# A one-layer fp32 decoder: first tiles normalised one by one, a norm ahead of the W2 splits, and more products in three fp32r parts

**Trace summary.** One profiled execution on the slowest core, in us unless ns is written; L12 is line 12 of the kernel. 1 busy time (PEld: TensorE's weight loads), 2 busy tenths in 40 slices (PEclk: granted clock), 3 DMA queues, 4 the chain that ended last, 5 costly groups with the idle time before them and its releaser, 6 DMA issues.

```text
span 151.9 us, 3241 instructions
## 1 busy us (share of the span) xinstructions
PE 146.9 (97%) x1099; PEld 124.7 (82%) x1099; DVE 105.4 (69%) x269; ACT 86.0 (57%) x247; POOL 93.6 (62%) x149
## 2 busy tenths in 40 slices
PE   6999999999999999999999799999999999999993
PEld 6874867768577896796978679989999999999993
DVE  0558895885956557889698667558555889867813
ACT  3119667575936537698568418569742564446540
POOL 1444988789696771759819831685751545756740
PEclk9999999999999999999999999999999999999999
DMA  4999440279300000000000000210000000401001
GB/s 120 233 256 346 88 132 10 69 205 324 103 0 0 4 0 0 0 0 6 0 0 0 4 0 2 60 46 4 0 4 0 0 0 5 189 20 37 4 0 37
DMA packets 15968, 8.77 MB, mean 58 GB/s; under 512 B 7320, under 2 KB 14672, under 8 KB 15952
## 3 DMA queue, kind: packets, MB, share of 16 engines
q1 hardware_dynamic: 15680, 8.44, 20.5%
q10 hardware_dynamic: 272, 0.13, 0.3%
HBM read 8.29 MB, written 0.28 MB: 56 GB/s over the span
## 4 chain that ended last, share of the span: by engine, by line
PE 92%; DVE 4%; ACT 1%; POOL 1%; issue 1%; POOLq 0%
PE bank L696 10%; PE bank L682 10%; PE bank L719 9%; PE bank L894 8%; PE bank L705 8%; PE bank L839 5%; PE bank L664 5%; PE bank L841 5%; PE bank L840 5%; PE bank L735 4%; PE bank L860 3%; PE bank L623 3%; PE bank L862 3%; PE bank L861 3%; PE bank L797 2%; PE bank L787 2%
## 5 line engine op out<-in xcount | busy, mean ns | idle before, releaser
L374 POOL TENSOR_SCALAR probs<-probs,rden 128x256 f32<-128x256 f32 x64 | 29.7, 482 | 17.4 <-DVE rden L1047 17.3
L520 ACT ACTIVATE probs<-bank,nmax 128x256 f32<-128x256 f32 x64 | 29.4, 481 | 11.8 <-DVE nmax L1042 11.8
L570 ACT ACTIVATE hid<-bank,b1s 128x256 f32<-128x256 f32 x64 | 25.2, 477 | 16.8 <-PE bank L841 16.8
L528 ACT ACTIVATE probsT<-bank 128x512 f32<-128x512 f32 x32 | 16.5, 600 | 12.8 <-PE bank L705 12.8
L1042 DVE TENSOR_REDUCE nmax<-bank 128x2 f32<-128x512 f32 x32 | 20.3, 678 | 2.0 <-PE bank L696 2.0
L417 POOL CAST hid_hi<-hid 128x512 fp32r<-128x512 f32 x18 | 13.0, 728 | 12.0 <-ACT hid L570 11.5
L839 PE MATMUL bank<-xThi,w1hi 128*128 128x256 f32 x64 | 18.7, 293 | 0.0
L1187 DVE TENSOR_TENSOR hid_lo<-hid,hid_hi 128x512 fp32r<-128x512 f32 x18 | 15.3, 870 | 4.2 <-POOL hid_hi L417 4.2
L840 PE MATMUL bank<-xTlo,w1hi 128*128 128x256 f32 x64 | 17.8, 279 | 0.0
L841 PE MATMUL bank<-xThi,w1lo 128*128 128x256 f32 x64 | 17.8, 279 | 0.0
L682 PE MATMUL bank<-xaT,wqkv 128*128 128x256 f32 x64 | 17.0, 390 | 0.1
(11 more groups left out here) (123 smaller groups left out, 298.0 us busy)
## 6 DMA issues: line engine op xcount, KB each, us to landing
w1raw<-L_ffn_W SPq DMA_DIRECT2D x8, 256.0 KB, 3.9
w<-L_ffn_W SPq DMA_DIRECT2D x8, 256.0 KB, 5.2
wqkv<-L_attn_w_qkv SPq DMA_DIRECT2D x4, 256.0 KB, 4.7
probsT<-rows SPq DMA_DIRECT2D x1, 640.0 KB, 3.9
wqkv<-L_attn_w_qkv SPq DMA_DIRECT2D x4, 128.0 KB, 3.6
ctx_sb<-ctx SPq DMA_DIRECT2D x1, 512.0 KB, 4.8
wo<-L_attn_w_o SPq DMA_DIRECT2D x1, 512.0 KB, 5.8
probsT<-rows SPq DMA_DIRECT2D x1, 384.0 KB, 3.4
```

What stands on the lines that cost most here:

```text
L374: last = nc.gpsimd.tensor_scalar(probs[:, u % NP, t], probs[:, u % NP, t], rden[:, u, t:t + 1], 1.0, ALU.mult, ALU.mult)
L520: last = nc.scalar.activation(probs[:, u % NP, t], unit_bank(u)[:, t * S:(t + 1) * S], ACT.Exp, bias=nmax[:, u, t:t + 1], accum_out=den[:, ...
L570: last = nc.scalar.activation(hid[:, p % NHID, i], bank_hidden[p % 4][:, i * S:(i + 1) * S], ACT.Gelu, bias=b1s[:, c:c + 1])
```

**Timings so far.**

- time before, median of 3: 153.91 us (153.9 to 154.21)
- profiled execution: 153.68 us, span 151.9 us
- TensorE matmuls: 146.9 us busy (97%)
- VectorE: 105.4 us (69%)
- ScalarE: 86.0 us (57%)
- GpSimd: 93.6 us (62%)
- chain that ended last: TensorE 92%, VectorE 4%, ScalarE, GpSimd and issue 1% each
- granted TensorE clock: 1.00 in all stretches

**Computes.**

```python
def _L0_attn_ref(inputs, w_qkv, w_o):
    proj = jnp.einsum('bpv,havn->bhapn', inputs, w_qkv)
    q, k, v = proj[:, :, 0], proj[:, :, 1], proj[:, :, 2]
    attn = softmax(jnp.einsum('bhqn,bhkn->bhqk', q, k) * scale)
    out = jnp.einsum('bhqk,bhkn->bhqn', attn, v)
    return jnp.einsum('bpi,ij->bpj', concat(out), w_o)

def _L0_xattn_ref(X, C, sim_alpha, sim_beta):
    sim = sigmoid(sim_beta + sim_alpha * jnp.einsum('bkd,btd->bkt', C, X))
    mask = one_hot(argmax(sim, axis=1))          # each token's best context row
    out_k = (jnp.einsum('bkt,btd->bkd', sim * mask, X) + C) / (sum(mask) + 1.0)
    return X + jnp.einsum('bkt,bkd->btd', sim, out_k)

def _L0_ffn_ref(x, W1, b1, W2, b2, Wr, br):
    weights = softmax(top-2 of (xf @ Wr + br))
    h = gelu(jnp.einsum('td,edh->eth', xf, W1) + b1)
    expert_out = jnp.einsum('eth,ehd->etd', h, W2) + b2
    return jnp.einsum('etd,te->td', expert_out, weights)

x = x + _L0_attn_ref(_layernorm(x), w_qkv, w_o)
x = x + _L0_xattn_ref(_layernorm(x), ctx)
x = x + _L0_ffn_ref(_layernorm(x), W1, b1, W2, b2, Wr, br)
```

**Change tried.**

- The second layer of expert pass 4 is now also made of three fp32r products (`FIRST_SPLIT` 5 to 4).
- Queries and keys of steps 4 to 9, 12 and 13, and the values of batch two, are made of three fp32r products. GpSimd splits these weights (`split_projection`), VectorE the normalised inputs (`split_xa`).
- The first norm goes tile by tile, on VectorE and GpSimd; the first half of the value weights is loaded first; 8 filler matmuls instead of 10 stand ahead of the first transpose.
- GpSimd waits for norm 3's output before it splits the last W1 and the first W2 weights; W1 splits are spread over more steps, and W2's are reordered.
- Batch two's first transposes move ahead of an attention product, its copy goes ahead of a pair of exponentials; the context casts move from the end of k = 1, 2 into the middle of k = 2, 3.

```diff
-    FIRST_SPLIT = 5
+    FIRST_SPLIT = 4
...
+        QK_PARTS = [2, 3, 0]
+        PART_ORDER = [("v", 0), ("qk", 0), ("qk", 1), ("v", 1), ("qk", 2)]
+        PARTED = (4, 5, 6, 7, 8, 9, 12, 13)
...
-        WPIECES = [(0, 0, QUART), (1, 0, QUART), (2, 0, HALF), (0, QUART, QUART), (1, QUART, QUART),
+        WPIECES = [(2, 0, HALF), (0, 0, QUART), (1, 0, QUART), (0, QUART, QUART), (1, QUART, QUART),
...
+            def split_projection(n):
+                kind, k = PART_ORDER[n]
+                if kind == "v":
+                    pool.wait_ge(ld_w[(0, 5)[k]], 16)
+                    w, hi, lo = wqkv[:, 2, k * HALF:(k + 1) * HALF], wv_hi[:, k], wv_lo[:, k]
+                else:
+                    j = QK_PARTS[k]
+                    pool.wait_ge(wq_scaled, 1 if j == 0 else 3)
+                    pool.wait_ge(ld_w[2 if j == 0 else 7], 16)
+                    w, hi, lo = wqkv[:, 0:2, j * S:(j + 1) * S], wqk_hi[:, k], wqk_lo[:, k]
+                nc.gpsimd.tensor_copy(hi, w).then_inc(proj_hi_ready, 1)
+                pool.wait_ge(proj_hi_ready, n + 1)
+                nc.gpsimd.tensor_tensor(lo, w, hi.bitcast(F32), ALU.subtract).then_inc(proj_lo_ready, 1)
...
+            def root_first(t):
+                pool.wait_ge(var_first, t + 1)
+                nc.gpsimd.tensor_tensor(rstd[:, 0, t:t + 1], vare[:, 0, t:t + 1], half[:, 0:1], ALU.pow)\
+                    .then_inc(rstd_first, 1)
...
-            root(0)
+            for t in range(QT):
+                root_first(t)
             scale_queries(0)
             root(1)
             scale_queries(1)
...
+            split_projection(0)
             scale_queries(2)
-
+            split_projection(1)
+            FIRST_LAYERS = [(), (0,), (1,), (2, 3), (4,), (), (5,), ()]
             for k in range(TWOS):
...
-                if 2 * k < E:
-                    split_hi(2 * k)
-                    split_lo(2 * k)
-                    split_hi(2 * k + 1)
-                    split_lo(2 * k + 1)
+                if k < 3:
+                    split_projection(k + 2)
+                for e in FIRST_LAYERS[k]:
+                    split_hi(e)
+                    split_lo(e)
                 if k == 4:
-                    split_second(0)
                     root(2)
...
-            split_second(1)
-            split_second(2)
+            pool.wait_ge(norm_ready, QT * 4)
+            for e in (6, 7):
+                split_hi(e)
+                split_lo(e)
+            split_second(0)
             root(4)
-
             pool.wait_ge(norm_ready, QT * 5)
-            for j in range(3, len(PARTS)):
+            for j in range(1, 4):
                 split_second(j)
...
+            round_hidden(4, 0)
+            round_hidden(4, 1)
             sigmoid(2)
             sigmoid(3)
             round_hidden(5, 0)
             round_hidden(5, 1)
+            split_second(4)
+            split_second(5)
             round_hidden(6, 0)
             root(5)
...
# ScalarE, pair k
                 exponentials(u)
+                if k == 1:
+                    copy_xaT(1)
                 exponentials(u + 1)
                 if k == 0:
                     copy_v(1)
-                if k == 1:
-                    copy_xaT(1)
...
# TensorE, project_v(n)
+                if n >= 4:
+                    pe.wait_ge(proj_lo_ready, PART_ORDER.index(("v", h2)) + 1)
+                    pe.wait_ge(xa_split, B)
+                    dst, tok = v_bank(n)[:, 0:HALF], slice(t * P, (t + 1) * P)
+                    nc.tensor.matmul(dst, xThi[:, tok], wv_hi[:, h2], start=True, stop=False)
+                    nc.tensor.matmul(dst, xThi[:, tok], wv_lo[:, h2], start=False, stop=False)
+                    nc.tensor.matmul(dst, xTlo[:, tok], wv_hi[:, h2], start=False, stop=True).then_inc(v_psum, 1)
+                    return
...
# TensorE, project(s)
+                if s in PARTED:
+                    k, cols, tok = QK_PARTS.index(j // 2), slice(j % 2 * P, (j % 2 + 1) * P), slice(b * S, (b + 1) * S)
+                    pe.wait_ge(proj_lo_ready, PART_ORDER.index(("qk", k)) + 1)
+                    pe.wait_ge(xa_split, b + 1)
+                    for a in range(2):
+                        dst = proj_bank(s)[:, a * S:(a + 1) * S]
+                        nc.tensor.matmul(dst, wqk_hi[:, k, a, cols], xThi[:, tok], start=True, stop=False)
+                        nc.tensor.matmul(dst, wqk_hi[:, k, a, cols], xTlo[:, tok], start=False, stop=False)
+                        last = nc.tensor.matmul(dst, wqk_lo[:, k, a, cols], xThi[:, tok], start=False, stop=True)
+                    last.then_inc(proj_psum, 1)
+                    return
...
-            keep_busy(10)
-            turn_first()
+            keep_busy(8)
+            turn_first(0)
             keep_busy(1)
+            turn_first(1)
             project_v(0)
...
                 scores(s + 1)
+                if k == 1:
+                    turn_tiles(1, xn)
                 if k == 0:
                     project_v(1)
                     project_v(2)
                 else:
                     attend(s - 2)
                     attend(s - 1)
-                if k == 1:
-                    turn_tiles(1, xn)
...
# VectorE
+            def first_stats(t):
+                after(done(nc.vector.bn_stats(stats[:, 0, t], xr[:, t])))
+                after(done(nc.vector.bn_aggr(mv[:, 0, t], stats[:, 0, t])))
+                nc.vector.tensor_scalar(vare[:, 0, t:t + 1], mv[:, 0, t, 1:2], EPS, None, ALU.add).then_inc(var_first, 1)
+
+            def first_apply(t):
+                dve.wait_ge(rstd_first, t + 1)
+                nc.vector.tensor_scalar(xn[:, t], xr[:, t], mv[:, 0, t, 0:1], rstd[:, 0, t:t + 1],
+                                        ALU.subtract, ALU.mult).then_inc(norm_ready, 1)
...
+            def split_xa(b):
+                tok = slice(b * S, (b + 1) * S)
+                dve.wait_ge(xaT_ready, QT + b)
+                after(done(nc.vector.tensor_copy(xThi[:, tok], xaT[:, tok])))
+                nc.vector.tensor_tensor(xTlo[:, tok], xaT[:, tok], xThi[:, tok].bitcast(F32), ALU.subtract)\
+                    .then_inc(xa_split, 1)
...
-            layernorm_stats(0, xr)
-            layernorm_apply(0, xr, xn)
+            for t in range(QT):
+                first_stats(t)
+            for t in range(QT):
+                first_apply(t)
             dve.wait_ge(ld_x[1], 16)
             layernorm_stats(1, xr)
+            split_xa(0)
             copy_qk(0)
             copy_qk(1)
...
                 row_max(u + 3)
                 reciprocal(u + 1)
+                if k == 1:
+                    split_xa(1)
+                if k in (2, 3):
+                    copy_context(k - 2)
                 if k == 0:
                     copy_v(2)
                 elif k < 6:
                     copy_two(s - 2)
...
-                if k in (1, 2):
-                    copy_context(k - 1)
...
                 if n == 3:
+                    rest_hidden(4, 0)
+                    rest_hidden(4, 1)
+                    context_rows(1)
                     rest_hidden(5, 0)
-                    context_rows(1)
                     rest_hidden(5, 1)
-                if n == 4:
-                    cross_residual(1)
-                    rest_hidden(6, 0)
-                    layernorm_apply(5, xr, xn)
+            weight_split(4)
+            cross_residual(1)
+            rest_hidden(6, 0)
+            layernorm_apply(5, xr, xn)
```

More of the change, by code:

```diff
@@ L67, in decoder_layer @@
         w2lo_first = sb("w2lo_first", [P, NW, HC, D], F32R)
+        with nc.sbuf_tensor("wqk_hi", [P, 3, 2, S], F32R) as wqk_hi, nc.sbuf_tensor("wqk_lo", [P, 3, 2, S], F32R) as wqk_lo:
+            pass
         w2hi = sb("w2hi", [P, E - PLAIN, HC, D], F32R)
@@ L121, in decoder_layer @@
         wgtT = sb("wgtT", [E, T])
+        with nc.sbuf_tensor("wv_hi", [P, 2, H * N // 2], F32R) as wv_hi, nc.sbuf_tensor("wv_lo", [P, 2, H * N // 2], F32R) as wv_lo:
+            pass
         hid = sb("hid", [P, NHID, 2, S])
@@ L197, in decoder_layer @@
         wq_scaled = sem("wq_scaled")
+        proj_hi_ready = sem("proj_hi_ready")
+        proj_lo_ready = sem("proj_lo_ready")
+        xa_split = sem("xa_split")
         ehi_ready = sem("ehi_ready")
@@ L200, in decoder_layer @@
         step_done = sem("step_done")
+        var_first = sem("var_first")
+        rstd_first = sem("rstd_first")
         var_ready = sem("var_ready")
@@ L363, in split_lo @@
                     .then_inc(elo_ready, 1)
+            def root_first(t):
+                pool.wait_ge(var_first, t + 1)
+                nc.gpsimd.tensor_tensor(rstd[:, 0, t:t + 1], vare[:, 0, t:t + 1], half[:, 0:1], ALU.pow)\
+                    .then_inc(rstd_first, 1)
             def root(m):
                 n, b = NORMS[m]
-                pool.wait_ge(var_ready, m + 1)
+                pool.wait_ge(var_ready, m)
                 nc.gpsimd.tensor_tensor(rstd[:, n, b * QT:(b + 1) * QT], vare[:, n, b * QT:(b + 1) * QT],
```

(15 more changed lines are left out.)

**After the run.** Run time went up by 1.2%.

The changed kernel took 155.95 us (median of 4, 155.35 to 156.28) where the kernel before took 153.97: a ratio of 1.0122, 95% interval 1.0088 to 1.0155, so about 2 us slower. The forecast was 152.6 us, faster. The profiled execution was the fastest of the four, 155.35 us with a span of 153.5 us; before it was 153.68 us with a span of 151.9. The two traced executions differ by 1.7 us and the medians by 2.0, so some 0.3 us of the loss is in no trace. The granted TensorE clock was 1.00 in both.

The account below looks back on a forecast made before the run. TensorE was taken to bound the kernel, busy 146.9 of 151.9 us. Savings of 2.1 + 0.9 + 0.3 less 2.0 us of new idle gave 1.3 us less: 152.6 us, range 151.0 to 154.1.

Parts of the forecast that it names:

- 2.1 us leave TensorE: TensorE: fp32r products save 1.1 us in query/key projections, 0.6 in value matmuls, 0.35 in expert 4, together 2.1 us.
- 0.9 us from the norm ahead of the splits: Batch one's norm before expert 0: ahead of GpSimd's W2 splits, about 0.9 of TensorE's 1.0 us wait goes.
- 0.3 us at the start: Kernel start: first norm tile by tile, fewer stages batched, value weights loaded first, taken to save 0.3 us.
- 2.0 us of new idle time from VectorE's order: Second to fourth pairs of steps: split and context casts ahead of bank-freeing copies idle TensorE 0.5 to 0.8 us each.
- GpSimd's splits take the place of splits that move to quieter steps, and should fit: GpSimd: five projection splits replace weight splits moved to quieter steps and should fit; no time was added to the sum.
- expert 4's rounding delays the second batch's router: Slow side, second batch's router: expert 4's rounding delays it, with contended casts making 154.6 us; slower by over 0.2%, chance 0.13.

**Why the prediction was wrong.**

**The main cause.** The change took 2.2 us of busy time off TensorE and put 3.8 us of waiting in its place. Most of the waiting comes from where other engines' work stands in their order, and not from the three-part products themselves. Two such orderings were undone one after the other, and each gave back 1.6 us. First, VectorE's two context operations, 1.4 us together, were moved ahead of the copies that empty the banks in the third and fourth pair of steps (k = 2 and 3): with that move alone on the kernel before, it took 155.11 us against 153.84, and with that move alone undone in the changed kernel, 154.32 against 155.95. Second, GpSimd's last two W2 splits, 3.8 us, were put between the rounding of pass 5 and the last layer norm of the second batch: with all W1 and W2 splits moved forward, so that the W2 splits were done at 102.4 us, the casts being back already, the kernel went from 154.32 to 152.72 us. (3.8 us is their length undisturbed; in the changed kernel they filled 4.7 us, from 114.5 to 119.2.) With both mended the change is 0.75% faster than the kernel before (152.72 us against 153.88).

**"2.1 us leave TensorE."** Right for each product. With the casts back, from start to start, a step's projection took 0.81 us instead of 0.96 and the last value product of pair 3 took 0.77 instead of 0.93, where the forecast had 0.14 and 0.15 us less. That TensorE's busy time fell by 2.2 us looks like the same number and is partly luck: 0.7 of it lies ahead of the first scores, where two filler matmuls are gone and all starts earlier, and in pairs 1 to 6 it fell by 1.2 us where the forecast has 1.7. (The last matmul before a wait is recorded with its whole 0.40 us, where the next would have started after 0.23, so more waits make more busy time.)

Wrong as a term of the sum in attention. With the casts back the pairs k = 2 and 3 were only 0.11 and 0.10 us shorter than before the change, where by the forecast's own prices they should have been 0.4 and 0.6 us shorter (two projections each, one value product in the first and two in the second). TensorE waits 0.38 us there for the copy of `qk`. Before the change the copy of pair 2 ended 5.66 us after the pair's scores began and the second projection started at 5.81. With the casts back the copy ended at 5.51, only 0.15 us earlier, though TensorE came back to the bank 0.3 us earlier, and the second projection started at 5.87. Most of the gain was turned into a wait, because the bank's way through VectorE got hardly shorter. For pass 4 of the experts the term held: the stretch around it gained 0.35 us.

**"0.9 us from the norm ahead of the splits."** Right, and too small. The two tiles took 0.60 us instead of 1.96, and from the last scores to the first expert layer the trace was 1.2 us shorter.

**"0.3 us at the start."** Right in direction, and in these two traces too small. The first tile was normalised at 4.77 us instead of 5.33, and pair 0's scores started at 8.80 instead of 9.51: 0.7 us. Part of that may be chance: the input arrived 0.15 us earlier in the second trace, and over all traces taken the scores start at 8.80 to 9.12 us with the new start (six kernels) and at 9.35 and 9.51 with the old one.

**"2.0 us of new idle time from VectorE's order."** Right in mechanism, mis-sized: TensorE stood 3.0 us more between 16 and 48 us, and these pairs grew by 2.1 us net of the shorter products. For k = 2 and 3 the forecast named only the second projection's delay. Each of them has two waits in a row, at the value product (0.76 us, for the bank that the context holds) and at the projection (0.42 us), and their sum is 1.2 us. The pair k = 1 has 0.23 and 0.47 us at the same two places, within the 0.5 to 0.8 that the forecast had for it.

**"GpSimd's splits take the place of splits that move to quieter steps, and should fit."** This is the step that failed outright: it stood in the sum as nothing and cost 1.9 us in its stretch. Nothing in the forecast looks at GpSimd's order in the expert passes. With five projection splits put in and W1's spread over later steps, W2's came later too, pass 4's rounding came on top, and two W2 splits were left for the stretch between 114.5 and 119.2 us. GpSimd was only 70% busy over the span, but here it had no pause: the chain of waits ran through the splits, the rounding and the square root, and TensorE stood 1.4 us for the norm, while the stretch grew by 1.9 us. The forecast did name "expert 4's rounding delays the second batch's router" in its way to the slow side, which it priced at 154.6 us, with a chance of 0.13 for any slower result. The place was right, the culprit was not: with pass 4 still rounded and split and the W2 splits gone from there, the stretch was back to 15.4 us from 17.2, against 15.3 before the change. The runs do not part the two ways in which the splits hurt, as work ahead of the square root in GpSimd's queue and by stretching VectorE's operations.

**The balance.** Forecast for attention's pairs were 1.7 us of shorter products less 2.0 of idle time, so +0.3 us; the trace shows +2.1 in pairs 1 to 3 and -0.1 behind them, 1.7 us more than forecast. The +1.9 us at the second batch's last norm was not in the sum at all. Either of these two alone would have turned the forecast gain into a loss. Against these stand 0.3 us more than forecast from the first batch's norm and 0.4 us more from the start. Together -1.3 became +1.6 us of span.

**A theory of mine that fell on the way.** It was that the last two W2 splits only had to go behind pass 6's rounding. That kernel took 156.72 us, 0.8 us more than the changed one. Taking the wait away at the norm (1.39 to 0.16 us) moved it to the input's split (0.52 us) and to the rests of pass 7 (1.24 us).

**What to carry to other kernels.**

A transfer of work to an engine with a low average load must be placed, not just counted: write out the receiving engine's queue around every operation on the chain, here the square root of a norm, and see what now stands ahead of it, down to the work that was pushed back by what was pushed in. When a product through a single bank gets faster, the time to empty the bank can become the limit, as it did here; check the copy's place in its engine's order before counting the gain, and look twice before you put another operation ahead of it. If a wait goes away and the time doesn't, look for the same work's next victim before you doubt the reading.

**What the runs showed of the hardware.**

Operations of VectorE and GpSimd stretched each other in these traces when they overlapped, and which ones did is selective. A subtraction of two SBUF operands, `hid_lo`, took 0.69 us alone; two of them took 2.77 us beside GpSimd's W2 splits, and one took 1.09 us beside its scaling of `thT`. GpSimd's own subtraction `w2lo` took 1.27 us alone and 1.32 and 1.61 us in that stretch, its rounding `w2hi` 0.61 and 1.07 us. In the changed kernel the product `outk<-outk,rcnt`, SBUF operands only, took 0.81 us while GpSimd was at work, where it had taken 0.42; the addition just before it, which reads one operand from PSUM, took 0.41 us beside GpSimd's work and 0.41 us without it.

```profile
112.76 0.41 DVE L1188 TENSOR_TENSOR outk<-bank,ctx_sb 128x256 f32<-128x256 f32 x1
...
113.28 0.81 DVE L1192 TENSOR_TENSOR outk<-outk,rcnt 128x256 f32<-128x256 f32 x1
```

Before the change, with GpSimd idle at both:

```profile
113.16 0.42 DVE L1105 TENSOR_TENSOR outk<-outk,rcnt 128x256 f32<-128x256 f32 x1
...
113.57 0.41 DVE L1101 TENSOR_TENSOR outk<-bank,ctx_sb 128x256 f32<-128x256 f32 x1
```

The Trainium skill, "GPSIMD Engine Reference", section "Specifications", says that GpSimd's SBUF interfaces are shared with VectorE, with contention for instructions in a two-port mode or with two SBUF inputs. The traces agree: 0.42 against 0.81 for the operation with two SBUF inputs and 0.41 in both cases for the one with a PSUM input. So the block of GpSimd work ahead of the second batch's last norm stood in the way twice, once in GpSimd's own queue and once by stretching VectorE's rests.
